# Register loads of TensorE's weight addresses: six of eight registers instead of three of sixteen

## The diff under test

Each load of sixteen registers becomes two of eight. In the hidden layer they stand ahead of columns 3 and 6 (before: one ahead of column 5). In the output layer they stand ahead of columns 1, 3, 5 and 7 (before: ahead of 2 and 7). The same registers are loaded from the same table, 48 a step.

```diff
             def load_adr(s, first):
-                regs = [pe.alloc_register(f"adr{s}_{first + n}") for n in range(2 * NH)]
-                pe.reg_load(regs, adr.rearrange("p e n -> p (e n)")[:, ds(at_row[s] + first, 2 * NH)])
+                regs = [pe.alloc_register(f"adr{s}_{first + n}") for n in range(NH)]
+                pe.reg_load(regs, adr.rearrange("p e n -> p (e n)")[:, ds(at_row[s] + first, NH)])
...
-                    if c == NH // 2 + 1 and s >= 1:
-                        load_adr(s - 1, 4 * NH)
+                    if c in (3, 6) and s >= 1:
+                        load_adr(s - 1, 4 * NH + (c // 3 - 1) * NH)
...
                     if s + 2 < S:
-                        if c == 2:
-                            load_adr(s + 2, 0)
-                        if c == NH - 1:
-                            load_adr(s + 2, 2 * NH)
+                        if c % 2:
+                            load_adr(s + 2, c // 2 * NH)
...
-            load_adr(0, 0)
-            load_adr(0, 2 * NH)
+            for n in range(4):
+                load_adr(0, n * NH)
...
-            load_adr(1, 0)
-            load_adr(1, 2 * NH)
+            for n in range(4):
+                load_adr(1, n * NH)
...
                 else:
                     load_adr(s, 4 * NH)
+                    load_adr(s, 5 * NH)
```

## What the kernel has to compute

```python
x = x + tanh(g_xattn) * xattn(layernorm(x), ctx_768, ...)
h = layernorm(x)
gate = softmax(h @ gate_w + gate_b)
topk_values, topk_indices = top_k(gate, 2)
hidden = relu(einsum('bsd,edh->bseh', h, w1) + b1)          # e = 8, h = 1024
expert_out = einsum('bseh,ehd->bsed', hidden, w2) + b2
x = x + tanh(g_ffn) * sum(topk_values * take(expert_out, topk_indices))
```

## Baseline

| what | value |
|---|---|
| median of 3 runs | 588.35 us |
| the profiled execution: its time, its span | 588.6 us, 586.8 us |
| TensorE matmul busy | 518.3 us (88%) |
| TensorE weight load busy | 429.6 us (73%) |
| ScalarE busy | 425.7 us (73%) |
| VectorE busy | 394.7 us (67%) |
| GpSimd busy | 276.3 us (47%) |
| chain that ended last | PE 60%, DVE 15%, ACT 10%, issue 9% |
| granted TensorE clock, mean | 0.919 |

### Profiler output for the unedited kernel

How to read it: one execution, slowest core, us unless ns; L and a number is a source line. 1 busy time by engine, 2 the same in 40 slices (tenths; PEclk the granted TensorE clock), 3 DMA queues, 4 the chain that set the end, 5 groups by cost and what they waited for, 6 DMA issues and landing times.

```text
span 586.8 us, 15796 instructions
## 1 busy us (share of the span) xinstructions
PE 518.3 (88%) x4767; PEld 429.6 (73%) x4768; DVE 394.7 (67%) x1132; ACT 425.7 (73%) x1093; POOL 276.3 (47%) x292
## 2 busy tenths in 40 slices
PE   8968827658999998989999898999999999999991
PEld 3546415427788887778888776888899999999981
DVE  3269788797866667886666777775565565665560
ACT  1659698588766665777666667887888888888870
POOL 3110328644763225778622376885775233233222
PEclk9895565578999999999999999999999999999996
DMA  6999503144633214243432423434433332332221
GB/s 147 369 382 374 203 4 131 59 138 142 180 75 48 45 23 119 39 93 85 96 55 29 96 53 48 120 86 75 84 58 50 55 57 40 54 58 41 36 28 18
DMA packets 47635, 57.08 MB, mean 97 GB/s; under 512 B 6856, under 2 KB 43198, under 8 KB 47424
## 3 DMA queue, kind: packets, MB, share of 16 engines
q1 hardware_dynamic: 32223, 36.60, 20.5%
q0 software_dynamic: 14064, 18.55, 18.3%
q10 hardware_dynamic: 1264, 0.93, 0.5%
HBM read 33.19 MB, written 24.49 MB: 98 GB/s over the span
## 4 chain that ended last, share of the span: by engine, by line
PE 60%; DVE 15%; ACT 10%; issue 9%; DMA 2%; ACTq 1%; DVEq 1%; POOL 1%; POOLq 0%
PE hid L1822 9%; PE hid L1826 8%; PE bank L1844 7%; PE bank L1846 7%; PE bank L1845 7%; PE hid L1825 4%; PE hid L1823 4%; ACT pool L921 3%; DVE pool L1474 2%; PE hid L1520 2%; PE bank L1803 2%; DMA out_dram<-pool,idx 2%; PE bank L1664 2%; DVE w1l L1016 2%; PE bank L1682 1%
## 5 line engine op out<-in xcount | busy, mean ns | idle before, releaser
L683 POOL DMA_INDIRECT out_dram<-pool,idx x71 | 115.5, 1627 | 194.9 <-DVE pool L1489 166.9
L921 ACT ACTIVATE pool<-hid,b1s 128x128 f32<-128x128 f32 x568 | 168.9, 374 | 13.0 <-PE hid L1826 6.1
L1822 PE MATMUL hid<-pool,w1h 128*128 128x256 f16 x568 | 155.8, 274 | 9.3 <-issue 4.4
L1844 PE MATMUL bank<-w2h,pool 128*128 x568 | 154.8, 273 | 3.9 <-issue 3.4
L1826 PE MATMUL hid<-pool,w1h 128*128 128x256 f16 x568 | 155.8, 274 | 0.0
L1846 PE MATMUL bank<-w2h,pool 128*128 x568 | 154.8, 273 | 0.0
L1845 PE MATMUL bank<-w2l,pool 128*128 x568 | 154.8, 273 | 0.0
L1474 DVE TENSOR_TENSOR pool<-hid,pool 128x512 f32<-128x512 f32 x142 | 96.5, 689 | 68.5 <-ACT pool L921 68.4
L1823 PE MATMUL hid<-pool,w1l 128*128 128x128 f16 x568 | 125.0, 220 | 0.0
L1825 PE MATMUL hid<-pool,w1l 128*128 128x128 f16 x568 | 125.0, 220 | 0.0
L930 ACT ACTIVATE pool<-pool 128x512 f16<-128x512 f32 x142 | 89.8, 636 | 34.9 <-DVE pool L1474 34.9
(11 more groups left out here) (276 smaller groups left out, 751.4 us busy)
## 6 DMA issues: line engine op xcount, KB each, us to landing
pool<-xs SPq DMA_DIRECT2D x71, 132.5 KB, 2.3
pool<-in_L_ffn_w_dram SPq DMA_DIRECT2D x8, 1024.0 KB, 9.4
xb<-in_x_dram SPq DMA_DIRECT2D x4, 1024.0 KB, 10.3
out_dram<-xb SPq DMA_DIRECT2D x4, 1024.0 KB, 5.2
w1h<-in_L_ffn_w_dram SPq DMA_DIRECT2D x2, 1024.0 KB, 10.8
w1l<-in_L_ffn_w_dram SPq DMA_DIRECT2D x2, 1024.0 KB, 12.2
w2h<-in_L_ffn_w_dram SPq DMA_DIRECT2D x2, 1024.0 KB, 14.3
w2l<-in_L_ffn_w_dram SPq DMA_DIRECT2D x2, 1024.0 KB, 12.8
```

Of the source, the lines that this page charges most:

```text
L683: g.indirect_dma_start(out=out_rows, out_offset=bass.IndirectOffsetOnAxis(ap=idx[s % U][:, 0:1], axis=0), in_=y2[s % 3], in_offset=None, c ...
L921: a.activation(hb[:, c * P:(c + 1) * P], bank[c // 2][:, (2 * (c % 2) + 1) * P:2 * (c % 2 + 1) * P], ACT.Identity, bias=b1s[:, ds(e * NH + ...
L1822: t.matmul(o, wh, xhl, start=True, stop=False)
L1844: t.matmul(o, hh[s % 2][:, hs], wh, start=c == 0, stop=False)
```

## Timing with the edit

Run time went up by 4.8%.

The changed kernel takes 617.03 us (median of 8 runs, 615.94 to 619.66) against 588.94 us for the kernel before in the same comparison. The ratio is 1.0477, 95% interval 1.0456 to 1.0497: slower by 28 us. The profiled execution took 617.38 us with a span of 615.6 us, and the mean granted clock was 0.92 as before.

A forecast was written before the change was run, and what follows sets the result against it. TensorE was taken to bound the expert steps. Added loads in dry steps (3.6 to 7.2 us) less about 2 us from shorter loads gave net about 3 us on 588.35: predicted 591.5 us, range 585 to 604.

The forecast's parts named there:

- The kernel is bound by TensorE: Expert steps: TensorE busy throughout 450 to 550 us, so register loads hide behind queued matmuls.
- No change from about 410 us on: Steps without attention work: the sequencer has slack, added loads stay hidden and cost nothing.
- some 12 steps: 150 to 400 us: 35 waits for issue, 12.7 us in all, about three a step where the sequencer ran dry.
- The 3 us forecast: Net loss in dry steps: added loads 3.6 to 7.2 us, less about 2 us from shorter loads in hidden columns.
- the term taken as zero: Late steps, from about 410 us on: added loads hidden by slack, no change.
- The price of an added load: Dry steps: each of three added loads exposed by 0.1 to 0.2 us, 3.6 to 7.2 us in all.
- the case in a sentence of its own: Full steps with little sequencer slack: three fixed costs lengthen each, time passes 600 us; slower overall had chance 0.46.
- The larger part of a load is fixed: Inferred from one dry step's gaps: one register idled the weight load 0.27 us, sixteen 0.33 and 0.17 us.
- the strongest way to the other side: Cost goes by register; halves hide, 0.33 and 0.17 us stalls go in about 12 steps: 584.5 us; faster, chance 0.2.

## Review

### Why the direction was right and the size was not

**The main cause.** The change takes 28 us more (617.03 against 588.94, ratio 1.0477 [1.0456, 1.0497]) because TensorE's sequencer (the part that reads the instructions in order and issues them) has to do three more register loads in each of 71 steps, and it had next to no time left. While it loads registers it issues no matmuls: after 430 us the changed kernel has 81 gaps of over 0.15 us ahead of a weight load, and 80 of them end 0.03 us after the end of a register load. Beside each load go about 0.16 us more (the hand-over), of which about 0.10 us come with the register operation that works out the address. By the trace, in late steps, those without attention work (us; the loads of a step include the one of the offset register, "the rest" is the step without the loads' own time, the last column counts the register operations that work out addresses):

| kernel | us | late step | loads a step | loads' own time | the rest | register operations |
|---|---|---|---|---|---|---|
| before, three of sixteen | 588.9 | 5.50 | 4 | 4.24 | 1.26 | 3 |
| hidden layer's load split alone | 597.0 | 5.73 | 5 | 4.32 | 1.41 | 4 |
| the change, six of eight | 617.0 | 6.18 | 7 | 4.45 | 1.73 | 6 |
| the same, in pairs at the old places | 619.5 | 6.19 | 7 | 4.42 | 1.77 | 6 |
| the change with five addresses fixed | 590.3 | 5.57 | 7 | 4.38 | 1.19 | 1 |
| pairs of fifteen and one | 762.7 | 8.30 | 7 | 6.53 | 1.77 | 6 |
| sixteen and thirty-two | 625.7 | 6.19 | 3 | 4.08 | 2.11 | 2 |

The change adds 0.68 us to a late step: 0.21 us to the loads' own time and 0.47 us (three times 0.16) to the rest. That the larger part is the hand-over is read from these sums. That a register operation is dear is shown by a run: with five of the six taken away the changed kernel fell by 27 us to 590.3 us, with as many loads, and the rest of its late step fell by 0.54 us, about 0.11 us for each. It has two operations fewer than the kernel before, so it pays back more than the change had added. Taking the operation away meant fixed addresses (most columns use the weights of the first expert), so the cost is that of the operation and what follows it together, not of its 46 ns alone.

**The kernel is bound by TensorE, whose matmuls fill every late step, and the register loads hide behind them.** This is the step of the prediction that failed. The first half was so: 50.00 of 50 us busy, 5.48 us a step. But a full matmul unit says nothing on how much time its sequencer has to spare. With the hidden layer's load alone split in two, the kernel took 597.0 us, 0.23 us more in each late step, so it had next to none: 4.24 us of loads and 1.26 us of the rest make the 5.50 us of the step. The Trainium skill, page "Advanced Engine Details and Errata", section "Sequencer and Instruction Queues", describes a sequencer that pushes engine instructions into a queue and executes control instructions itself; it adds that others can be read and queued meanwhile. The trace agrees with the first: matmuls run on behind a load of 1.28 us. It speaks against the second for a register load: ahead of the end of one of 2.28 us TensorE's weight loads stood still for 0.75 us, and the next one came 0.03 us after its end.

**No change from about 410 us on; the cost is only in the some 12 steps in which the sequencer has run dry.** The reverse. The last 30 steps gave 19.2 of the 28 us at 0.64 us each, while the first 38 gave 6.6 us. In those, attention matmuls probably give the sequencer time; no run isolates this. The 3 us forecast for that first part was low by half; the term taken as zero, the late steps, was the large one. The price of an added load was nearly right: 0.1 to 0.2 us was forecast, and 0.23 us (0.68 us for three) is what a late step lost. What failed is in how many steps it is paid. The prediction named the case in a sentence of its own (with little slack in a full step, three fixed costs lengthen each step and the time passes 600 us), and that is what happened; it should have been the main case.

The count of dry steps rests on gaps put down to "issue" ahead of the hidden layer's weight loads, 35 of them with 12.7 us from 150 to 400 us. Eight of these, 4.5 us, end with a wait of the sequencer for a semaphore that VectorE had just raised; the other 27, 8.3 us, stand behind a register load. The gap of 0.99 us that ended at 255.42 us, read as a sequencer run dry, is one of the eight: the sequencer's wait at L1812 ended at 255.35 us, 0.03 us behind the semaphore of VectorE's L1474. The profile puts such waits down to VectorE on the matmul side (kernel before, 150 to 400 us: us in total, times, longest):

```profile
PE hid L1822 <- DVE pool L1474: 3.2, 6, 0.8
```

**The larger part of a load is fixed; one register costs nearly as much as sixteen.** Read from gaps (0.27 and 0.33 us), which mix a load's length with how much work was queued. The loads' own records say: one register 0.30 to 0.49 us, eight 0.59, sixteen 1.11 to 1.35, thirty-two 2.2 to 2.3. So one register takes between a fifth and under half of what sixteen take, and eight about half. Splitting at eight therefore added only 0.21 us to the loads' own time, and the larger part of the loss, 0.47 us, is the hand-over.

**Slower as the direction, and the strongest way to the other side.** Slower was right, for the reason that loads were added, but 3 us was forecast and 28 measured, outside the range of 585 to 604 us. The other side (bursts of sixteen outrun the queue, halves hide) was wrong for sixteen: with halves at the same three places the kernel took 619.5 us. Its 584.5 us did not follow from its own terms either: 0.33 and 0.17 us saved in 12 steps are 6 us, which gives about 582.4 us. A burst does hurt at thirty-two registers: with one load of thirty-two in place of two of sixteen in the output layer the kernel took 625.7 us.

The avoidable error came first: the text ahead of the prediction says that register loads have no records. They have, under the source line of the load. Four loads of 4.24 us in a step of 5.48 us would have warned that little could be added. That it was next to nothing took the run with one more load to show.

Open: some loads of eight took about 0.2 us longer at the same place of each step (0.77 to 0.83 against 0.59 us), and why was not tried.

### What to carry to other kernels

Where an engine's instructions take addresses from registers, treat its sequencer as an engine of its own: add up its register loads, with about 0.16 us beside each one here, and compare the sum with the time of a step. Leave room for the other instructions: of the 1.26 us beside the loads before the change, three hand-overs explain 0.5, and the other 0.8 us were not slack. Both must hold: the sum of all loads and this rest below the step, and each single load shorter than the work issued ahead of it. Before a load is split or merged, read the duration of loads of that size in the trace, and first ask whether its address needs to be computed at all: for the changed kernel, fixed addresses in five of six loads were worth 27 us (617.0 to 590.3 us). That kernel leaves out the step's expert, so it gives the price of the operations and is no replacement.

### What the runs showed of the hardware

A register load from SBUF is not proportional to its registers: one took 0.30 us (0.49 us for the offset register from another table), eight 0.59 (0.77 to 0.83 at two places of the step), fifteen 1.58 to 1.81, sixteen 1.11 to 1.35, thirty-two 2.2 to 2.3 (medians by place in a late step). Fifteen cost more than sixteen. The numbers would fit pieces of eight, four, two and one, each with a price of its own, but only these counts were run, so that is an inference. The Trainium skill, page "Runtime: NRT & Kernel Launch", section "Instruction fetch mechanics", gives about 200 ns for each register even in bulk, for loads from HBM; no run here shows loads from HBM, and from SBUF eight came to 74 ns each.

The record of the register operation is 46 ns, but with it gone the distance between two loads fell by 0.10 us. The record is less than half of what such an operation costs. The Trainium skill, page "Perfetto Trace Analysis", section "Per-engine timelines", says that only the execution of a sequencer instruction is profiled and not what stands before and behind it; the trace agrees.
